# Writing out the 48 items of the second stage on four engines, and copying the attention output ahead of the layer norm's scaling

### Which function is being tuned?

```python
def attn_layer(x, Wqkv, qs, ksc, Wo):          # 16 heads of 64, windows of 32
    q, k, v = split(x @ Wqkv)
    q = rotary(l2norm(q) * qs)
    k = rotary(l2norm(k) * ksc)
    return local_attention(q, k, v) @ Wo       # softmax over 64 keys

def ffn_layer(x, g, bln, W1, b1, W2, b2):
    xn = (x - mu) / jnp.sqrt(var + 1e-05) * g + bln
    a, gate = jnp.split(xn @ W1 + b1, 2, -1)
    return a * jax.nn.gelu(gate, approximate=False) @ W2 + b2

for i in range(6):
    x = attn_layer(shift_tokens(x), Wqkv[i], ...) + x
    x = ffn_layer(shift_tokens(x), ln_g[i], ...) + x
```

### What was edited?

The four engines' loops over the second stage's items are replaced by Python loops: every item is written out in the program, and the values waited for, the layer's index and the addresses are constants. SyncE's program keeps its loops. In VectorE's slot the copy of the attention output stands ahead of the "early" share of the feed-forward part, which is the layer norm's scaling in slot 3 and the first gated product in slot 5.

```diff
--- before.py
+++ after.py
@@ -787,12 +787,8 @@
                 for i in range(UNITS):
                     slot(n, i)
 
-            item(-1)
-            item(0)
-            item(1)
-            with pe.Fori(2, LAST) as n:
+            for n in range(-1, ITEMS):
                 item(n)
-            item(LAST)
 
             def turn_out(b):
 
@@ -1109,9 +1105,9 @@
                 ffn("keys")
                 if held(passed[0]):
                     sum_squares(*passed, 0)
-                ffn("early")
                 if held(earlier[0]) and i % 2 == 1:
                     copy_y(earlier[0], earlier[1] // 2)
+                ffn("early")
                 if held(passed[0]):
                     sum_squares(*passed, 1)
                 ffn("sums")
@@ -1138,12 +1134,8 @@
             dve.wait_ge(S["tabs"], 1)
             dve.wait_ge(S["a_pv"], BATCH * A_PAIRS)
             dve.memset(k_bd[D:P, :, 0], 0.0).then_inc(S["k_zero"], 1)
-            item(-1)
-            item(0)
-            item(1)
-            with dve.Fori(2, LAST) as n:
+            for n in range(-1, ITEMS):
                 item(n)
-            item(LAST)
             for i in range(UNITS):
                 slot(ITEMS, i)
                 if i == 0:
@@ -1396,11 +1388,8 @@
                     act.wait_ge(stored[b % 2], 16 * (b // 2))
                 act.activation(fin_tok[b % 2], fin_bank[b % 2][:].rearrange("p (t e) -> p t e", e=E), ACT.Copy).then_inc(S["fin_out"], 1)
 
-            item(-1)
-            item(0)
-            with act.Fori(1, LAST) as n:
+            for n in range(-1, ITEMS):
                 item(n)
-            item(LAST)
             for i in range(UNITS):
                 slot(ITEMS, i)
                 if 2 <= i < BATCH:
@@ -1546,19 +1535,8 @@
             pool.memset(k_bd[0:D, :, 1], 0.0).then_inc(S["k_zero"], 1)
             for i in range(3, UNITS):
                 slot(-1, i)
-            item(0)
-            with pool.Fori(1, BATCH - 1) as n:
-                item(n)
-            if depth > 1:
-                item(BATCH - 1, layer=1)
-                if depth > 2:
-                    with pool.Fori(1, depth - 1) as l:
-                        with pool.Fori(0, BATCH - 1) as j:
-                            item(l * BATCH + j)
-                        item(l * BATCH + BATCH - 1, layer=l + 1)
-                with pool.Fori(ITEMS - BATCH, LAST) as n:
-                    item(n)
-            item(LAST)
+            for n in range(ITEMS):
+                item(n, layer=n // BATCH + 1 if n % BATCH == BATCH - 1 and n < LAST else None)
             for i in range(3):
                 slot(ITEMS, i)
```

### What does the profiler show before the change?

How to read it: one execution, slowest core, us unless ns; L and a number is a source line. 1 busy time by engine, 2 the same in 40 slices (tenths; PEclk the granted TensorE clock), 3 DMA queues, 4 the chain that set the end, 5 groups by cost and what they waited for, 6 DMA issues and landing times.

```text
span 4663.2 us, 137146 instructions
## 1 busy us (share of the span) xinstructions
PE 4116.5 (88%) x44560; PEld 2887.4 (62%) x44560; DVE 3604.9 (77%) x7019; ACT 3155.3 (68%) x10869; POOL 2412.0 (52%) x2203
## 2 busy tenths in 40 slices
PE   7888888888989899899888988998889999989997
PEld 5666666665666566666666666666666666666664
DVE  5656666667888888788878878888888888878885
ACT  4555555555867677677767777776767777777775
POOL 2000000005766666666666666666666666666663
PEclk9999999998999999999999999999999999999998
DMA  2111111112222232222322223222232222322222
GB/s 37 60 49 45 47 43 60 60 44 53 64 57 58 67 83 64 57 58 61 92 62 59 58 59 92 64 60 58 59 92 64 59 61 59 93 63 56 59 60 69
DMA packets 218326, 287.43 MB, mean 62 GB/s; under 512 B 70356, under 2 KB 88146, under 8 KB 217810
## 3 DMA queue, kind: packets, MB, share of 16 engines
q1 hardware_dynamic: 204754, 254.52, 22.0%
q0 software_dynamic: 13056, 25.17, 1.9%
HBM read 48.79 MB, written 29.36 MB: 17 GB/s over the span
## 4 chain that ended last, share of the span: by engine, by line
PE 46%; issue 29%; DVE 12%; ACT 7%; POOL 4%; DVEq 1%; DMA 1%; SPq 0%; ACTq 0%; POOLq 0%
PE pj L395 6%; PE px L693 6%; PE po L639 5%; PE pj L397 5%; PE pj L396 5%; PE ps L610 5%; PE po L715 3%; DVE rot L962 3%; PE pt L621 3%; DVE n L973 2%; PE po L703 2%; PE ps L606 2%; PE po L710 2%; DVE xn L1055 1%; ACT hidden L1338 1%
## 5 line engine op out<-in xcount | busy, mean ns | idle before, releaser
L1419 POOL TENSOR_TENSOR qkn<-qkn,rot 128x512 f32<-128x512 f32 x768 | 980.4, 1277 | 526.3 <-DVE rot L962 513.2
L1429 POOL TENSOR_TENSOR qkn<-qkn,rn 128x512 f32<-128x512 f32 x768 | 816.4, 1081 | 268.6 <-ACT rn L1276 268.6
L1324 ACT ACTIVATE pp<-ps,nm 128x64 f32<-128x64 f32 x3072 | 919.1, 309 | 34.2 <-DVE nm L983 33.6
L395 PE MATMUL pj<-w_hl,x_lo 128*128 128x512 f32 x1600 | 890.9, 557 | 39.3 <-DVE rot L962 27.5
L961 DVE TENSOR_TENSOR qkn<-pj,tab_c 128x512 f32<-128x512 f32 x768 | 526.3, 685 | 182.6 <-ACT sq L1264 171.6
L397 PE MATMUL pj<-w_hl,x_hi 128*128 128x512 f32 x1600 | 646.1, 404 | 0.0
L396 PE MATMUL pj<-w_hl,x_hi 128*128 128x512 f32 x1600 | 644.2, 403 | 0.0
L1324 ACT ACTIVATION_READ_ACCUMULATOR pp<-ps,nm 128x1 f32 x3072 | 628.9, 205 | 0.0
L1436 POOL TENSOR_TENSOR pp<-pp,ri 128x512 f32<-128x512 f32 x384 | 402.8, 1049 | 428.7 <-DVE ri L991 402.2
L1264 ACT ACTIVATE sq<-pj 128x512 f32<-128x512 f32 x768 | 460.9, 600 | 202.7 <-PE pj L397 192.8
L1288 ACT ACTIVATE k_bd<-px 64x512 f32<-64x512 f32 x384 | 226.9, 591 | 483.8 <-PE px L693 483.3
(11 more groups left out here) (133 smaller groups left out, 7473.9 us busy)
## 6 DMA issues: line engine op xcount, KB each, us to landing
vw<-qv SPq DMA_DIRECT2D x3072, 64.0 KB, 2.0
wsplit<-w_hl SPq DMA_DIRECT2D x48, 512.0 KB, 3.1
w_hl<-wsplit POOLq DMA_DIRECT2D x48, 512.0 KB, 4.9
raw<-in_Wqkv SPq DMA_DIRECT2D x24, 256.0 KB, 2.7
sq<-in_Wqkv SPq DMA_DIRECT2D x6, 512.0 KB, 4.0
w_ffn<-in_Wo SPq DMA_DIRECT2D x6, 512.0 KB, 5.2
x_tok<-in_x SPq DMA_DIRECT2D x8, 256.0 KB, 4.6
x<-xin SPq DMA_DIRECT2D x8, 256.0 KB, 2.2
```

The lines of the kernel that those rows point to most:

```text
L395: pe.matmul(bank, a_lo, b_hi, start=True, stop=False)
L1324: m = act.activation(v[:, h], ps[i % 2][:, h * D:(h + 1) * D].rearrange("p (f k) -> p f k", f=2), ACT.Exp, bias=nm[:, i % 2, h:h + 1], acc ...
L1419: pool.tensor_tensor(v, v, rot[:, k], ALU.add).then_inc(S["added"], 1)
L1429: pool.tensor_tensor(v, v, rn[:, t, lo:lo + 8].unsqueeze(2).to_broadcast([P, 8, D]), ALU.mult).then_inc((S["q_normed"], S["k_normed"])[k], 1)
```

### What were the times without the change?

| | before |
|---|---|
| median of 3 | 4689.31 us (4686.93 to 4691.54) |
| profiled execution | 4664.91 us, span 4663.2 us |
| PE, DVE, ACT, POOL busy | 88%, 77%, 68%, 52% |
| mean granted TensorE clock | 0.957 |
| second stage | from about 1085 us to the end |
| chain that ended last | PE 46%, issue 29%, DVE 12%, ACT 7%, POOL 4% |
| instruction queue (q8) | 429 packets, 7.03 MB |

### What did the forecast say?

The prediction took TensorE to set the second stage's pace, stalling at its loop's jumps back. Terms of 255, 30 and 50 us sum to 335 us, all on the path: 4689 - 335 = 4354 us, predicted 4350, range 4280 to 4425 us.

### Faster or slower?

Faster: a run takes 6.9% less time than it did.

| | before | after |
|---|---|---|
| median | 4688.12 us (4 runs, 4678.56 to 4691.54) | 4361.91 us (4 runs, 4359.31 to 4366.88) |
| ratio | | 0.9308, 95% interval 0.9292 to 0.9325 |
| profiled execution | 4664.91 us | 4366.88 us |
| mean granted TensorE clock | 0.957 | 0.985 |

What follows compares the result with a forecast made beforehand.

Steps and rivals of the forecast that it cites:

- 37 stalled boundaries at 6.9 us, 255 us: Second stage, TensorE's jump back: some 37 of 44 boundaries stall, each costing about 6.9 us with its slow clock; 255 us.
- 30 us for reaching the pace of the written-out item: Second-stage items go from 68.7 to 67.4 us, 44 x 1.3 = 57 us; 30 us taken, as it partly overlaps the stalls.
- Half of the wait for the copied attention output, 50 us: Copy ahead of layer norm's scaling: TensorE waited 106.8 us in 44 times for it; half taken, 50 us.
- If fetches fall behind in straight code, 4785 us: All four engines' fetches lag mid-item, two 4 us stalls an item against one removed: 4785 us; slower by over 0.2%: 0.04.
- The first term: TensorE's stalls at second-stage item boundaries with the slow clock, 37 x 6.9 = 255 us.
- the second: Second-stage items reaching the written-out item's 67.4 us from 68.7 us, taken as 30 us.

### Why was the prediction right, and where its terms were off?

The prediction said 4350 us (4280 to 4425); 4361.91 us was measured.

**The main cause.** The larger part of the gain, 186 us, is the jump back of TensorE's loop. TensorE's hardware loop stalled at 36 of its 44 jumps back: the branch took 3832 ns in the median against 56 ns on VectorE, and after some 20 matmuls TensorE waited another 2.0 us. Its waits for issue at these two places were 97.1 and 68.8 us. Behind each of the 36 stalls the granted clock fell to its low level, 1.2 GHz, for 3.4 us or more. With TensorE's items alone written out the kernel took 4480.1 us against 4666.2 us, which is the 186 us. With the loop kept but three items in its body, a third of the jumps and the same arithmetic on registers, it took 4546.7 us, 120 us less, or about two thirds of the 186. This settles it against the rival that the register arithmetic of TensorE's waits was the cost.

**"37 stalled boundaries at 6.9 us, 255 us."** The mechanism was right, the size too large. The count was nearly right: 36 boundaries stall. The price of 6.9 us was read from a single pass of 75.61 us with a stall and one of 68.71 us without, and that pass was among the dearest: its branch took 4892 ns where the median is 3832 ns, and its clock stayed low for 10.2 us where no other stall had more than 6.8 us. The median distance over the 44 passes was 74.4 us, and 36 x (74.4 - 68.7) = 205 us would have been nearer to the 186 us measured. The rest is that not every pass came down to 68.7 us with the stalls gone: 17 of 39 took 70.1 to 70.4 us, and in 16 of these the clock fell elsewhere in the item. One pass was taken where all 44 were there to be had.

**"30 us for reaching the pace of the written-out item."** A pass without a stall took 68.7 us and the item already written out 67.4 us; the prediction had 44 x 1.3 = 57 us for that and took only 30 of it, as overlapping with the stalls. It was too small, and its engine was not named. Writing out VectorE too, beside TensorE, took the time from 4480.1 to 4412.3 us, 68 us. It is not VectorE's jump: with TensorE written out and three items in the body of VectorE's loop the time stayed at 4485.8 us. With VectorE written out, TensorE's waits for it fell, by 18 us for the copied attention output and by 14 us for the rotary product. Of the 68 us, 26 came in the five items in which GpSimd loads the next layer's weights, which the prediction had left out. That the rest of VectorE's part is its register operations for waits and addresses is argued, since nothing else of its loop is left, and not shown. ScalarE's and GpSimd's loops cost nothing that could be measured: 4412.3 us with them, 4413.0 us without.

**"Half of the wait for the copied attention output, 50 us."** It measured 51 us (4412.99 to 4361.91 us with the copy ahead of the scaling). TensorE's waits for the copy and for the scaled layer norm together went from 93.4 to 48.3 us: half the wait came back at the gate's matmul, as the prediction supposed. That the sum is met so closely is in part luck, since the waits are not all of it: some 15 us come from nine passes in which the clock had fallen to 1.2 GHz for 3.4 us at the wait for the copy, and no longer did. With all loops kept, the same edit gave a ratio of 0.9924 (0.9888 to 0.996), 33 us.

**"If fetches fall behind in straight code, 4785 us."** This was the prediction's strongest way to a slower kernel, and it did not come: items stay 67.2 us apart to the end of the stage (69.3 to 69.9 us where a layer ends), and the granted clock from 1300 to 4200 us is 1.00 where it was 0.96. The bytes of instructions went from 7.74 MB (7.03 + 0.71) to 8.20 MB (6.16 + 2.04), about the same, as was assumed.

**The sum.** 186 + 68 + 51 = 305 us against the 4666 us that the kernel before took beside the experiments, 335 us in the prediction. The three are differences of successive kernels, so they add up by construction; in another order they may split otherwise, as the 33 and the 51 us for the copy show. The first term was 69 us too large, the second 38 us too small, and the errors partly made up for each other. The measured 326 us of the result holds some 20 us by which the kernel before itself differed between its sets of runs. That the forecast time came within 12 us is therefore in part luck; that the loops were the cost, and TensorE's jump the largest part, is not.

### What carries over to other kernels?

In a hardware loop, look for the branch's own record on the engine that sets the pace, and for its wait on "issue" at the first operation of the next pass. If the branch takes microseconds there, write the passes out, or put several into one body: with three in a body two thirds of the cost were gone. On VectorE, whose branch takes 56 ns, a larger body gained nothing and writing out gained 68 us; on ScalarE and GpSimd writing out bought nothing. Take the price of a boundary from all passes, not from one.

When two consumers wait on one busy engine, put the short operation whose consumer is already waiting ahead of the long one, and count what comes back: here a wait of 91 us became one of 48 us elsewhere. Look at the granted clock behind the wait too: behind waits of 2.0 us for the copy it fell in nine of 39 passes and cost each 1.7 us; behind waits of 1.0 us at the gate's matmul no pass was slower.

### What did the hardware show that I had not expected?

- One and the same compare-and-branch took 56 ns on VectorE and 83 to 4947 ns on TensorE, with a median of 3832 ns. The Trainium skill gives about 108 ns for it under "Advanced Engine Details and Errata", section "Control Flow Timing"; TensorE's trace differs by more than thirty times, and the measurement decides.
- The jump cost TensorE three times at the boundary at 2036 us: 3.83 us ahead of its first matmul, 1.58 us more after 20 further matmuls, and a granted clock of 0.50 for 10.2 us, in which four transposes took 1.05 us and not 0.44. Eight of 44 boundaries showed neither wait (the branch at 2109.6 us took 233 ns); that no instruction packet moves at these is all that the trace tells of why.
- The body's length alone does not tell which branch stalls. TensorE's one-item body has some 1640 records in the trace and its branch took 3832 ns; VectorE's three-item body has 708 and its branch 63 ns, hardly more than the 56 ns of the one-item body.
- VectorE's 128x512 product (`xn` times `rstd`) took 4350 to 4362 ns in the kernel before, not some 1550 ns, in items in which GpSimd issues the next layer's weight loads, and no more than 2564 ns once VectorE's program was written out. The instance at 1624.9 us starts after GpSimd's issue of a weight load (done at 1624.4 us) and runs beside three of its own 128x512 operations (the second line is two):

```profile
1625.41 1.27 POOL L1419 TENSOR_TENSOR qkn<-qkn,rot 128x512 f32<-128x512 f32 x1
1626.64 2.03 POOL L1429 TENSOR_TENSOR qkn<-qkn,rn 128x512 f32<-128x512 f32 x2
```

  The product ends at 1629.2 us, 0.6 us after the last of them. It is the same at all five layer's ends. So the traces point to GpSimd's own operations, which the issues of the loads put beside the product, as what it waits for; no run tests it.
- The kernel's repeatability changed with the loops: 4640 to 4692 us for the kernel before, 4359 to 4367 us for the one written out.
